# Moving the residual's statistics to the last quarter of an MLP, and dequantising a weight unit in two halves

### What does this kernel compute?

```python
embs = weight[sequence]; h = einsum('bsd,btd->bst', embs, embs) / sqrt(64)
h = h + mixer(layernorm(h))
h = h + mlp(layernorm(h))
def layernorm(x):                    # the last axis, 512 wide
    return (x - mean(x)) / sqrt(var(x) + 1e-5)
def mlp(x):                          # w_fc 2048x512, w_proj 512x2048
    z = maximum(x @ dequantised(w_fc).T, 0.0)
    return (z * z) @ dequantised(w_proj).T
def dequantised(w):                  # per block of 64
    for s in linspace(0.4, 1.0, 16): # keep the scale with the least squared error
        scale = max(abs(w)) / 15 * s
    return clip(round(w / best_scale), -15, 15) * best_scale
```

### What does the change do?

The mixer stores h alone to a new DRAM tensor `h_dram` and computes no statistics. In the first quarter VectorE copies the matmul's sums into `res`, where before it multiplied them by the factor and added them to h, and no `acc_dram` load precedes it; in the second and third it adds without a factor. In the last quarter h is loaded into `h_sb` (the space of `q_dif`, which is free there), VectorE computes its statistics, and after the last addition `finish_group` multiplies the sum by the factor and adds h; the output is stored behind that. A unit is dequantised, transposed and split in two halves of 512 columns, with semaphores of their own: on GpSimd the first half is ready at tile 7 of a body where the whole was at tile 8, and the second half at tile 8; TensorE transposes the first half at tile 10 as before, the second at tile 14.

```diff
-SELECT_AT, SCALE_AT, CLIP_AT, WEIGHTS_AT = 4, 5, 6, 10
+SELECT_AT, SCALE_AT, CLIP_AT, WEIGHTS_AT = 4, 5, 6, (10, 14)
...
-        ACC = KT * D + KT
+        ACC = KT * D
         x_dram = nc.dram_tensor("x_dram", [SEQS, P, XPARTS * TOK], BF16).ap()
         acc_dram = nc.dram_tensor("acc_dram", [SEQS, P, ACC], F32).ap()
+        h_dram = nc.dram_tensor("h_dram", [SEQS, P, ACC], F32).ap()
...
+        h_sb = q_dif[:].rearrange("p (e a) n -> p e (a n)", e=2)
...
+        def half_of(t, half):
+            return t[:, half * D:(half + 1) * D]
+
+        def pool_multiply(pool, u, half):
+
+            scale = qs[:, 6, half * (NB // 2):(half + 1) * (NB // 2)].unsqueeze(2).to_broadcast([P, NB // 2, QB])
             pool.wait_ge(clip_ready, u + 1)
-            pool.tensor_tensor(blocks(w_clip[:]), blocks(w_scaled[:]), per_block(qs[:, 6, :]), ALU.mult).then_inc(deq_step, 1)
-
-        def pool_change(pool, u):
-
-            pool.wait_ge(deq_step, u * 2 + 1)
-            pool.tensor_tensor(w_clip[:], w_clip[:], w_raw[:], ALU.subtract).then_inc(deq_step, 1)
-
-        def pool_weight(pool, u):
-
-            pool.wait_ge(deq_step, u * 2 + 2)
-            pool.tensor_tensor(w_q[:], w_raw[:], w_clip[:], ALU.add).then_inc(w_q_ready, 1)
+            pool.tensor_tensor(blocks(half_of(w_clip, half)), blocks(half_of(w_scaled, half)), scale, ALU.mult).then_inc(deq_step[half], 1)
+
+        def pool_change(pool, u, half):
+
+            pool.wait_ge(deq_step[half], u * 2 + 1)
+            pool.tensor_tensor(half_of(w_clip, half), half_of(w_clip, half), half_of(w_raw, half), ALU.subtract).then_inc(deq_step[half], 1)
+
+        def pool_weight(pool, u, half):
+
+            pool.wait_ge(deq_step[half], u * 2 + 2)
+            pool.tensor_tensor(half_of(w_q, half), half_of(w_raw, half), half_of(w_clip, half), ALU.add).then_inc(w_q_ready[half], 1)
 
         def pool_bias(pool, u):
 
-            pool.wait_ge(w_q_ready, u + 1)
+            pool.wait_ge(w_q_ready[0], u + 1)
             pool.tensor_tensor(w_bias[:], w_q[:, 0:D], bias_c[:], ALU.mult).then_inc(w_bias_ready, 1)
 
-        def pe_weights(pe, u, banks):
-
-            pe.wait_ge(w_q_ready, u + 1)
-            for part in range(2):
-                for k in range(KD):
-                    at = part * D + k * P
-                    last = pe.transpose(bank[banks[part]][:, k * P:(k + 1) * P], w_q[:, at:at + P], ident[:])
-                last.then_inc(w_t_ps, 1)
+        def pe_weights(pe, u, half, banks):
+
+            pe.wait_ge(w_q_ready[half], u + 1)
+            for k in range(KD):
+                at = half * D + k * P
+                last = pe.transpose(bank[banks[half]][:, k * P:(k + 1) * P], w_q[:, at:at + P], ident[:])
+            last.then_inc(w_t_ps[half], 1)
...
+            def store_h(p, e):
+                sp.wait_ge(h2_sb, p * 2 * KT + (e + 1) * KT)
+                sp.dma_start(h_dram[bass.ds(p * 2 + e, 1), :, :].rearrange("a p n -> p (a n)"),
+                             res[:, e, :]).then_inc(stored[e], 16)
+
             with sp.Fori(0, PAIRS - 1) as i:
                 for e in range(2):
                     store_x(i, e)
-                    sp.wait_ge(r3_ready, i * 2 + e + 1)
-                    sp.dma_start(acc_dram[bass.ds(i * 2 + e, 1), :, :].rearrange("a p n -> p (a n)"),
-                                 res[:, e, :]).then_inc(stored[e], 16)
+                    store_h(i, e)
                 for e in range(2):
                     sp.wait_ge(stored[e], i * 32 + 32)
                     sp.nop().then_inc(stage_free[e], 1)
 
             for e in range(2):
                 store_x(PAIRS - 1, e)
+                store_h(PAIRS - 1, e)
                 sp.nop().then_inc(x_in[e], 16)
+            for e in range(2):
+                sp.wait_ge(stored[e], PAIRS * 32)
                 sp.nop().then_inc(acc_in[e], 16)
-            for e in range(2):
-                sp.wait_ge(stored[e], (PAIRS - 1) * 32 + 16)
...
+            def load_h(g, e):
+                sp.dma_start(h_sb[:, e, :], h_dram[bass.ds(g, 1), :, :].rearrange("a p n -> p (a n)")).then_inc(h_in[e], 16)
+
+            def after_group(n, g, g_next, e, ph, turn):
 
                 if g_next is not None:
                     sp.wait_ge(z_ps, n * 2 * HC + (e + 1) * HC)
                     load_x(g_next, e)
-                sp.wait_ge(o_added, n * 2 * KT + KT * (e + 1) + KT)
-                if to_out:
+                if turn and ph == PHASES - 2:
+                    sp.wait_ge(err_ready, CHUNKS * NS)
+                    load_h(g_next, e)
+                if ph == PHASES - 1:
+                    sp.wait_ge(out_ready, (n - ph * PAIRS) * 2 * KT + KT * (e + 1))
                     sp.dma_start(out[bass.ds(g, 1), :, :].rearrange("a (k p) d -> p (a k) d", p=P),
-                                 res[:, e, 0:KT * D].rearrange("p (k d) -> p k d", d=D)).then_inc(acc_out[e], 16)
+                                 res[:, e, :].rearrange("p (k d) -> p k d", d=D)).then_inc(acc_out[e], 16)
                 else:
+                    sp.wait_ge(o_added, n * 2 * KT + KT * (e + 1) + KT)
                     sp.dma_start(acc_dram[bass.ds(g, 1), :, :].rearrange("a p n -> p (a n)"), res[:, e, :]).then_inc(acc_out[e], 16)
                 sp.wait_ge(acc_out[e], n * 16 + 16)
-                if g_next is not None:
+                if g_next is None:
+                    return
+                if ph == 0 and not turn:
+                    sp.nop().then_inc(acc_in[e], 16)
+                else:
                     load_acc(g_next, e)
+                if ph == PHASES - 1:
+                    load_h(g_next, e)
 
             for ph in range(PHASES):
                 last_phase = ph == PHASES - 1
                 for e in range(2):
-                    after_group(ph * PAIRS, SEQS - 2 + e, e, e, last_phase)
+                    after_group(ph * PAIRS, SEQS - 2 + e, e, e, ph, False)
                 with sp.Fori(1, PAIRS - 1) as i:
                     for e in range(2):
-                        after_group(i + ph * PAIRS, i * 2 - 2 + e, i * 2 + e, e, last_phase)
-                for e in range(2):
-                    after_group(ph * PAIRS + PAIRS - 1, SEQS - 4 + e, None if last_phase else SEQS - 2 + e, e, last_phase)
+                        after_group(i + ph * PAIRS, i * 2 - 2 + e, i * 2 + e, e, ph, False)
+                for e in range(2):
+                    after_group(ph * PAIRS + PAIRS - 1, SEQS - 4 + e, None if last_phase else SEQS - 2 + e, e, ph, True)
...
-                    pool_multiply(pool, u)
-                    pool_change(pool, u)
+                    for half in range(2):
+                        pool_multiply(pool, u, half)
+                    pool_change(pool, u, 0)
                 if more:
                     pool.wait_ge(emb3_ready, p + 2)
                     gather(p + 2, 0)
...
                     rsqrt_pair(p + 1)
                     scale_embeddings(p + 1)
                 if h == 1:
-                    pool_weight(pool, u)
+                    pool_weight(pool, u, 0)
+                    pool_change(pool, u, 1)
+                    pool_weight(pool, u, 1)
                     pool_bias(pool, u)
...
-                        pool_multiply(pool, u)
+                        pool_multiply(pool, u, 0)
+                        pool_change(pool, u, 0)
                     elif j == CLIP_AT + 1:
-                        pool_change(pool, u)
+                        pool_weight(pool, u, 0)
+                        pool_multiply(pool, u, 1)
                     elif j == CLIP_AT + 2:
-                        pool_weight(pool, u)
+                        pool_change(pool, u, 1)
+                        pool_weight(pool, u, 1)
...
-                    pe_weights(pe, u, MIX_W_BANK)
-                    pe.wait_ge(w_lo_ready, 2 * u + 2)
+                    for half in range(2):
+                        pe_weights(pe, u, half, MIX_W_BANK)
+                    for half in range(2):
+                        pe.wait_ge(w_lo_ready[half], u + 1)
...
-                                pe.wait_ge(w_lo_ready, 2 * u + 2)
+                                pe.wait_ge(w_lo_ready[0], u + 1)
+                            if s == 0:
+                                pe.wait_ge(w_lo_ready[1], CHUNKS if u is None else u)
...
-                        if s == WEIGHTS_AT // HC and c == 0 and u is not None:
-                            pe_weights(pe, u, MLP_W_BANK)
+                        if c == 0 and u is not None:
+                            for half in range(2):
+                                if s == WEIGHTS_AT[half] // HC:
+                                    pe_weights(pe, u, half, MLP_W_BANK)
...
-            def statistics(p, m):
-                e, k = divmod(m, KT)
-                dve.wait_ge(h2_sb, 2 * KT * p + m + 1)
-                dve.bn_stats(bn6[:, m, :], res[:, e, k * D:(k + 1) * D]).then_inc(bn_done, 1)
-
-            def aggregate(p, e):
```

(122 more changed lines are left out.)

### Where does the old version spend its time?

How to read it: one execution, slowest core, us unless ns; L and a number is a source line. 1 busy time by engine, 2 the same in 40 slices (tenths; PEclk the granted TensorE clock), 3 DMA queues, 4 the chain that set the end, 5 groups by cost and what they waited for, 6 DMA issues and landing times.

```text
span 1662.2 us, 20168 instructions
## 1 busy us (share of the span) xinstructions
PE 1486.9 (89%) x6397; PEld 710.3 (43%) x6524; DVE 1203.5 (72%) x1451; ACT 1158.9 (70%) x1617; POOL 751.5 (45%) x598
## 2 busy tenths in 40 slices
PE   3667786677599999999999999999999999999998
PEld 3333443334244444444444444444444444444443
DVE  4997897979979888988889898888889722112112
ACT  2766657556769797978788797979788744444443
POOL 4568666673435354352525354353525332222222
PEclk9888988889799999999999999999999999999999
DMA  3023211232124344443445344444444434443442
GB/s 115 1 95 120 95 71 52 92 120 89 63 88 167 147 181 165 183 165 146 184 162 186 140 183 148 173 175 165 171 160 176 158 139 165 171 152 146 167 174 101
DMA packets 59104, 230.56 MB, mean 139 GB/s; under 512 B 6192, under 2 KB 23088, under 8 KB 43184
## 3 DMA queue, kind: packets, MB, share of 16 engines
q1 hardware_dynamic: 40688, 212.12, 34.1%
q10 hardware_dynamic: 16320, 15.73, 3.0%
q0 software_dynamic: 2048, 2.10, 0.6%
HBM read 135.43 MB, written 94.50 MB: 138 GB/s over the span
## 4 chain that ended last, share of the span: by engine, by line
issue 36%; PE 31%; POOL 20%; DVE 9%; ACT 3%; DMA 1%; POOLq 0%; SPq 0%; DVEq 0%; ACTq 0%
POOL g_lo L648 10%; PE bank L859 4%; PE bank L858 4%; PE bank L862 4%; POOL w_q L432 3%; PE bank L848 2%; PE bank L847 2%; PE bank L846 2%; DVE q_dif L368 2%; POOL emb_next L549 2%; POOL w_scaled L417 2%; POOL w_clip L422 1%; PE bank L770 1%; PE bank L786 1%; DVE err L373 1%
## 5 line engine op out<-in xcount | busy, mean ns | idle before, releaser
L648 POOL TENSOR_TENSOR g_lo<-mix,g_hi 128x512 bf16<-128x512 f32 x256 | 344.2, 1345 | 734.4 <-ACT mix L1059 734.4
L368 DVE SCALAR_TENSOR_TENSOR q_dif<-q_left,w_norm 128x1024 f32<-128x1024 uint8 x256 | 383.7, 1503 | 8.9
L859 PE MATMUL bank<-pj_w,g_hi 128*128 128x512 bf16 x1024 | 388.1, 379 | 0.9
L858 PE MATMUL bank<-pj_w,g_hi 128*128 128x512 bf16 x1006 | 381.3, 379 | 0.6
L1053 ACT ACTIVATE mix<-bank,c_bias 128x512 f32<-128x512 f32 x256 | 175.1, 684 | 258.3 <-PE bank L848 253.4
L1284 DVE SCALAR_TENSOR_TENSOR res<-bank,res 128x512 f32<-128x512 f32 x256 | 174.4, 744 | 219.8 <-PE bank L862 219.4
L309 ACT ACTIVATE q_left<-w_norm,q_max 128x1024 uint8<-128x1024 f32 x256 | 290.3, 1142 | 54.6 <-DVE w_norm L360 51.3
L373 DVE TENSOR_REDUCE err<-q_dif 128x16 f32<-128x1024 f32 x256 | 308.2, 1209 | 7.1 <-ACT q_dif L314 7.1
L314 ACT ACTIVATE q_dif<-q_dif,neg_top 128x1024 f32<-128x1024 f32 x256 | 292.0, 1141 | 8.4 <-DVE q_dif L368 8.4
L862 PE MATMUL bank<-pj_w,g_lo 128*128 128x512 bf16 x983 | 287.4, 379 | 1.5
L1058 ACT ACTIVATE g_hi<-mix 128x512 bf16<-128x512 f32 x256 | 160.0, 625 | 3.8
(11 more groups left out here) (160 smaller groups left out, 2024.1 us busy)
## 6 DMA issues: line engine op xcount, KB each, us to landing
acc_dram<-res SPq DMA_DIRECT2D x62, 1026.0 KB, 5.3
res<-acc_dram SPq DMA_DIRECT2D x62, 1026.0 KB, 5.3
x_sb<-x_dram SPq DMA_DIRECT2D x62, 768.0 KB, 6.2
out<-res SPq DMA_DIRECT2D x16, 1024.0 KB, 4.3
x_dram<-x_sb SPq DMA_DIRECT2D x16, 768.0 KB, 4.4
w_next<-w_fc ACTq DMA_DIRECT2D x15, 256.0 KB, 3.7
w_next<-w_proj ACTq DMA_DIRECT2D x15, 256.0 KB, 4.3
w_raw<-w_fc ACTq DMA_DIRECT2D x15, 256.0 KB, 2.8
```

Source lines behind the costliest of these rows:

```text
L368: dve.scalar_tensor_tensor(out=q_dif[:, s % RING, :], in0=q_left[:, s % RING, :], scalar=SHRINKS[s], in1=w_norm[:], op0=ALU.mult, op1=ALU. ...
L648: pool.tensor_tensor(g_lo[:, j % GR, :], act_g[:, j % GR, :], g_hi[:, j % GR, :], ALU.subtract).then_inc(g_lo_ready, 1)
L858: pe.matmul(bank[O_BANK + k][:], ghi, w_h, start=(c == 0), stop=False)
L859: pe.matmul(bank[O_BANK + k][:], ghi, w_l, start=False, stop=False)
```

### How fast was the old version?

| what | value |
|---|---|
| time, median of 3 runs (lowest to highest) | 1663.68 us (1662.66 to 1667.21) |
| the profiled execution: its own time, its span | 1664.05 us, 1662.2 us |
| mean granted clock of TensorE | 0.962 of full speed |
| busy over the span: PE, DVE, ACT, POOL | 89%, 72%, 70%, 45% |
| loop of the mixer, 120 to 430 us: PE, DVE, ACT, POOL busy | 220.2, 267.5, 199.9, 199.1 of 310 us, clock 0.85 |
| first quarter, 470 to 780 us: PE, DVE, ACT, POOL busy | 303.5, 270.3, 264.5, 137.2 of 310 us, clock 1.00 |
| last quarter, 1370 to 1662 us: PE, DVE, ACT, POOL busy | 285.1, 56.5, 123.7, 72.7 of 292 us, clock 1.00 |
| statistics in the mixer, 120 to 430 us: L1174 (128x512 each), L1180 | 48 of 677 ns, 48 of 156 ns |
| addition of a quarter's sum, L1284 (128x512), whole span | 256 of 744 ns |
| dequantisation on POOL, mixer: L422, L427, L432 (128x1024) | 1898, 2368, 2344 ns |
| transfers of a group, issue to landing: `acc_dram` store and load, `x_sb` load, `out` store | 5.3, 5.3, 6.2, 4.3 us |

### Did it help?

The kernel now needs 1.1% less time.

The changed kernel takes 1644.99 us (median; 1641.08 to 1649.1), the kernel before beside it 1663.58 us: ratio 0.9885, interval 0.9852 to 0.9917, which is 13.8 to 24.6 us less. The execution that was profiled is the longest of its four: it took 1649.1 us itself, with a span of 1646.7 us, 15.5 us less than the span before.

| stage | before | after | difference |
|---|---|---|---|
| mixer up to the last step's first VectorE instruction | 414.2 | 416.3 | +2.1 |
| last mixer step | 41.4 | 35.9 | -5.5 |
| first quarter | 296.7 | 291.9 | -4.8 |
| second quarter | 302.0 | 296.2 | -5.8 |
| third quarter | 300.5 | 296.2 | -4.3 |

The account below looks back on a forecast made before the run. It took the mixer's loop as bound by a chain of waits and the first three quarters by TensorE, busy 98%. Terms +3, -6, -11 and +3 us sum to -11, so 1653; it predicted 1654 us, range 1642 to 1668.

Parts of the forecast that it names:

- The wait for the unit: First three quarters: TensorE's waits for the dequantised unit, 13.6 us in all, mostly go as the first half comes earlier: -11 us.
- VectorE's relief in the quarters: First three quarters: VectorE's lighter addition is off the path; no gain of its own counted.
- The mixer's last step: Last mixer step: statistics and aggregations, about 9 us, leave VectorE's chain ahead of the weights; 6 us taken as gain.
- The mixer's loop: Mixer loop: removing statistics from VectorE buys almost nothing; six GpSimd halves for three wholes may cost +3 us.
- The end: Last quarter: after the last matmul four more additions of 0.74 us stand ahead of the last store: +3 us.
- The way to a slower time: Last quarter: later stores and a second 1 MB load delay `x_sb`; 2 us late in 15 groups gives about 1680 us.

### Why was the prediction right, and which terms were off?

The main cause of the gain is that TensorE no longer waits for the dequantised unit in the first three quarters. The prediction named it as the largest of four terms. With the halves alone, and the statistics left in the mixer, these quarters took 882.6 us against 899.2 us before, and the whole kernel 1645.7 us against 1665.5 us, a ratio of 0.9879. That is as fast as the full change (1645.0 us, ratio 0.9885). The forecast was 1654 us within 1642 to 1668.

**The wait for the unit (forecast 11 us less, found 14.9, and 16.6 with the halves alone).** The mechanism was right and the size too small. The prediction took most of the 13.6 us that the list of waits showed; the quarters gave all of it and more. A listed wait is shorter than the time lost, because the matmul ahead of it is drawn 0.38 us long although the next one normally starts 0.22 us behind it. In the kernel before:

```profile
816.42 0.38 PE L847 MATMUL bank<-x_sb,cy 128*128 128x512 bf16 x1
816.64 0.38 PE L848 MATMUL bank<-x_sb,cy 128*128 128x512 bf16 x1
818.25 1.09 PE L445 MATMUL bank<-ident,w_q 128*128 128x128 f32 x8 [1.23 <-POOL w_q L432]
```

From 816.64 to 818.25 us are 1.61 us where 0.22 is the rule, so 1.39 us were lost and 1.23 listed. Seven of the 11 waits lie in the second and third quarters, which together took 592.3 us instead of 602.5 in the trace of every kernel with the halves and the later place: 1.46 us a wait. The Trainium skill (Perfetto Trace Analysis, Tensor Engine Instruction) says that a matmul's end in the trace is estimated and not observed; these rows agree.

The full change gained 1.7 us less in the first quarter than the halves alone. Near the quarter's start TensorE waits for `cx`, 2.1 us against 1.5, and behind the longer wait its granted clock was 0.50 for another 3.3 us, which costs about 1.6 us (an estimate: half of that stretch). Two stretches of the kernel after (stretch, length, TensorE's busy us and instructions, granted clock, DMA share, GB/s):

```profile
454.90:461.60 6.70, 4.59 (x22) 1.00 0.00 0
461.70:465.00 3.30, 3.30 (x10) 0.50 0.00 0
```

**Why the halves reach it.** The first half is ready 6.7 us behind the start of the tile where its dequantisation begins; the whole was ready after 12.8 us. But getting the first half early is only part of the cause. With the second half's transposes moved back to the place where the whole was transposed, the waits were 24.4 us instead of 13.6, the clock fell behind four of them, the first three quarters took 917.2 us against 899.2 before, and the kernel took 1678.0 us, 0.8% more than before (ratio 1.0077, interval 1.0059 to 1.0096). Six halves keep GpSimd longer than three wholes: from the first multiplication to the last weight 13.1 us (872.15 to 885.29) against 11.7 us (881.33 to 893.05), tiles between them included. The change wins because the half that is needed first is made first, and the other one's use is put a group later. The prediction had only the first of these.

**VectorE's relief in the quarters (forecast: off the path).** Right. With the statistics moved and the lighter additions, but a unit in one piece, the wait stayed at 13.6 us in 11 pieces.

**The mixer's last step (forecast 6 us less).** Right in kind and size: 41.4 us before, 35.9 after. In the three traces with the statistics moved the step took 35.6 to 36.1 us, in the four with them in place 41.4 to 41.7. With the statistics alone moved, the quarter behind it seems to give some of this back (298.2 us instead of 296.7), but that need not be their doing: the first quarter is as much longer in the kernel with the statistics in the mixer and the halves in the quarters only (291.9 us against 290.2 and 290.3 with halves everywhere). These two traces and the changed kernel's have the further 3.3 us at half the clock near the quarter's start, and the other four have not. Why TensorE's wait ahead of it is longer in these three stays open.

**The mixer's loop (forecast: no gain from VectorE, 3 us more for the longer GpSimd row).** VectorE's busy time between 120 and 430 us fell from 267.5 to 228.7 us, and the steps did not become shorter: from the first step's start to the last one's 351.3 us before and 352.6 after. Over all traces this stretch takes 348.5 to 353.5 us with the statistics in the mixer (four) and 345.2 to 352.6 without (three). So no gain shows, and one of a few us could not be told from the spread. The price of the halves was set too high: a unit's three operations took 6.6 us whole (1.898 + 2.368 + 2.344) and 7.1 us in six halves (twice 1.039 + 1.268 + 1.264), 0.5 us more in a step and not 1. It could not be seen in the time either: with whole operations in the mixer and halves only in the quarters the kernel took 1647.4 us, with halves everywhere 1644.5 us, ratios 0.9898 (0.9882 to 0.9914) and 0.9886 (0.9869 to 0.9902). Whether halves shorten the mixer by some us or the mixer varied is open; two traces of the same mixer code differ by 8.6 us.

**The end (forecast 3 us more).** Right: from the last matmul's start to the end of the span 7.8 us before (1654.36 to 1662.2) and 10.3 after (1636.44 to 1646.7). The chain of waits of the kernel after, with the finishing additions behind the plain ones:

```profile
1636.76 1.91 DVE res L1306 x3
1638.67 0.57 issue
1639.24 0.74 DVE res L1330
```

**The way to a slower time (a late `x_sb` load in the last quarter).** It did not come, but it was close. The output store comes about 3 us later, the load is issued 5.8 us behind it (7.0 before), takes 8.0 us instead of 4.4 by the median, and lands about 2 us before TensorE reads it (1479.8 against 1481.74); before the change it was about 7 (1470.22 + 4.4 against 1481.53).

**The sum.** The stages of the profiled execution add up to -15.5 us, with -14.9 in the quarters, where the forecast had -11 for the quarters and -11 in all. The medians differ by 18.6 us, with an interval of 13.8 to 24.6; no stage accounts for the 3 us between the two figures, and the profiled execution is the longest of its four. Alone, the moved statistics gave 4.5 us (1661.0 against 1665.5 us, ratio 0.9963, interval 0.9945 to 0.998). Beside the halves their share is not seen: the traces put it at about 6 us less in the last mixer step and 2.4 more in the last quarter, but the medians with and without them (1645.0 against 1645.7 and 1644.5 us) do not tell it from nothing.

### What carries over to other kernels?

Where an engine that is 98% busy waits a little once in every loop body, the listed waits were worth their full size here, and somewhat more (1.46 us for 1.24 listed); find out which part of the producer's result is used first, make that part first, and give the consumer of the rest a later place. Splitting alone can make matters worse: here the pieces together took longer, and a consumer that still needs both in the same place waits for the later end. Work taken from an engine that is busy but not in the chain of waits bought nothing that could be seen, except in the last step of a stage, where no successor hides it. And two traces are compared stage by stage only from marks that both of them hold: one missing record at the mixer's end makes the first three quarters of the kernel before look 1.1 us shorter (898.1 instead of 899.2).

### What did the runs show of the hardware?

Half the columns did not always mean half the time on GpSimd. In one body of the kernel after, the same half-size subtraction took 2.13 us (873.27) and 1.27 us (881.80). VectorE's timeline beside it:

```profile
872.47 1.80 DVE L377 SCALAR_TENSOR_TENSOR q_dif<-q_left,w_norm 128x1024 f32<-128x1024 uint8 x1
...
880.74 1.21 DVE L382 TENSOR_REDUCE err<-q_dif 128x16 f32<-128x1024 f32 x1
```

The slow one was issued while VectorE ran an instruction with two SBUF inputs (until 874.27), and ended 1.13 us behind that one's end; the quick one ran beside a reduction. This holds for every half in the quarters of that trace: the 33 half-size dequantisation instructions issued while VectorE ran that instruction took 2.02 to 2.15 us, the other 39 took 1.03 to 1.28. It goes the other way too: that VectorE instruction took 1.80 us, started while GpSimd's multiplication ran, against a median of 1.225 us over the trace. Over a unit in the quarters three wholes took 7.6 us (1.90 + 2.35 + 3.34) and six halves 9.9 us. That the two engines shut each other out is inferred from these times; the Trainium skill (SBUF — State Buffer, Who interferes with whom) says that a VectorE instruction with two SBUF inputs contends with a GpSimd instruction that reads SBUF, and that the contention is an exclusive lock. The rows agree.

A pause of TensorE can cost its clock too. With the second half's transposes moved back beside the first's, TensorE stood still for 2.2 us ahead of 891.25 us, and from 892.5 to 896.5 us the granted clock was 0.57 on average, with matmuls starting 0.43 us apart instead of 0.22, so most of the stretch went at the lower of the two levels, 1.2 GHz. Behind the other three pauses of that quarter matmuls kept their 0.22 us; over the three quarters the clock was 0.50 for 3.3 us or a little more behind four of the eleven pauses. In the kernel before, with pauses of 1.2 us, the granted clock from 470 to 1340 us was 1.00. The wait near the start of the first quarter shows the same: where it was listed at 2.1 or 2.2 us (three traces) the clock fell behind it, where at 1.4 or 1.5 us (four) it did not.
